# VectorE held during a pair of GpSimd gathers, and a threshold search cut into two interleaved halves

### Which function is being tuned?

```python
cap = int(CF * T / NE)                          # 1.2 * 1250 / 8 = 187
probs = softmax(xf @ gate_w.T + gate_b)
topw, topi = top_k(probs, 2)
routed = onehot(topi).sum(axis=1) > 0
wm = where(routed, w_te, -1.0)                  # 1250 tokens x 8 experts
sel_w, sel_idx = top_k(wm.T, cap)               # each expert's tokens
xg = xf[sel_idx]                                # gathered rows
h = gelu(einsum('ecd,edh->ech', xg, w1) + b1)
out = einsum('ech,ehd->ecd', h, w2) + b2
of = zeros((T, D)).at[sel_idx].add(out * sel_w)
```

### What does the change do?

VectorE waits, ahead of the last `first_lo` of weight piece 0, for a semaphore that GpSimd raises after the first `gather`. The search is written out in full, with the experts 0 to 3 and 4 to 7 as two halves; the bit constants come from a table that GpSimd fills early in the kernel.

```diff
+            for r in range(ROUNDS):
+                for j in range(3):
+                    last = g.memset(unit[:, r, j:j + 1], (j + 1) << (2 * (ROUNDS - 1 - r)))
+            last.then_inc(unit_made, 1)
...
             gather(0)
+            pool.sem_inc(first_gathered, 1)
...
             with pe.Fori(0, ROUNDS) as n:
                 pe.wait_ge(over_ready, n + 1)
-                mm(bank[0][0:TP, 0:3 * T * NE], ones_b[:], over[:, :, :].rearrange("p j f -> p (j f)"),
+                mm(bank[0][0:TP, 0:3 * T * EH], ones_b[:], over[:, 0].rearrange("p j f -> p (j f)"),
                    start=True, stop=True).then_inc(over_out, 1)
+                pe.wait_ge(over_ready2, n + 1)
+                mm(bank[4][0:TP, 0:3 * T * EH], ones_b[:], over[:, 1].rearrange("p j f -> p (j f)"),
+                   start=True, stop=True).then_inc(over_out2, 1)
...
+            class Half:
...
+                def compare(self, r):
+                    if r > 0:
+                        self.after("cand")
+                    s4 = [TP, 3, T, EH]
+                    v.tensor_tensor(self.over..., wm of the half, cand of the half, ALU.is_ge).then_inc(self.ready, 1)
...
+                def next_bits(self, r):
+                    self.after("thr")
+                    self.mark(v.tensor_tensor(next_cand[:, :, self.e], bc(unit[:, r + 1, :].unsqueeze(2), [TP, 3, EH]),
+                                              bc(thr[:, self.e].unsqueeze(1), [TP, 3, EH]), ALU.bitwise_or), "next")
+                def count(self, r):
+                    dve.wait_ge(self.out, r + 1)
+                    self.mark(v.tensor_reduce(n_over[:, :, self.e], ..., AX_X, ALU.add), "count")
...
+            for r in range(ROUNDS + 1):
+                if r < ROUNDS:
+                    lead.compare(r)
+                if r > 0:
+                    trail.count(r - 1)
+                if r < ROUNDS:
+                    lead.keep_bits(r)
+                if r > 0:
+                    trail.enough(r - 1)
+                if r < ROUNDS - 1:
+                    lead.next_bits(r)
+                if r > 0:
+                    trail.gained(r - 1)
+                if r < ROUNDS:
+                    lead.count(r)
+                if 0 < r < ROUNDS:
+                    trail.advance(r - 1)
+                if r < ROUNDS:
+                    lead.enough(r)
+                    trail.compare(r)
+                    lead.gained(r)
+                    trail.keep_bits(r)
+                    if r < ROUNDS - 1:
+                        lead.advance(r)
+                        trail.next_bits(r)
...
             first_lo(0, range(CH - 1))
             tokens(0, bank[6])
+            dve.wait_ge(first_gathered, 1)
             first_lo(0, (CH - 1,))
             slot_hot(2)
             tokens(1, bank[6])
```

More of the change, by code:

```diff
@@ L85, in gps_layer @@
     VALS = 5
+    ROUNDS, EH = 15, NE // 2
     HT = HID // P
@@ L128, in gps_layer @@
         join = keep("join", [VALS, 2])
+        unit = keep("unit", [TP, ROUNDS, 3], I32)
         graph = Region(nc, keep.at)
@@ L235, in gps_layer @@
         wm = moe("wm", flat)
-        bits = moe("bits", [TP, 3, NE], I32)
         thr = moe("thr", [TP, NE], I32)
-        next_bits = moe("next_bits", [TP, 3, NE], I32)
         cand = moe("cand", [TP, 3, NE], I32)
         next_cand = moe("next_cand", [TP, 3, NE], I32)
-        over = moe("over", [TP, 3, T * NE], BF16)
+        over = moe("over", [TP, 2, 3, T * EH], BF16)
         n_over = moe("n_over", [TP, 3, NE])
@@ L297, in gps_layer @@
         over_ready = sem("over_ready"); over_out = sem("over_out"); srch_step = sem("srch_step")
+        over_ready2 = sem("over_ready2"); over_out2 = sem("over_out2"); srch_step2 = sem("srch_step2"); unit_made = sem("unit_made")
         mask_ready = sem("mask_ready"); rank_out = sem("rank_out"); key_ready = sem("key_ready")
@@ L302, in gps_layer @@
         w_hi_ready = sem("w_hi_ready"); w_lo_ready = sem("w_lo_ready"); w_end_ready = sem("w_end_ready"); piece_out = sem("piece_out")
+        first_gathered = sem("first_gathered")
         xg_in = sem("xg_in"); xgT_out = sem("xgT_out"); x_hi_ready = sem("x_hi_ready"); x_lo_ready = sem("x_lo_ready")
@@ L306, in gps_layer @@
         y_out = sem("y_out"); y_ready = sem("y_ready"); y_stored = sem("y_stored")
-        EDGE_STEPS, EXP_AT, GEN_STEPS, SRCH, ROUNDS, ROUNDS_TURN = 8, 2, 9, 8, 15, 5
+        EDGE_STEPS, EXP_AT, GEN_STEPS = 8, 2, 9
         S_QKT, S_EDGE = 0, 2 * KD
@@ L1334, in _ @@
             v.memset(more[:], 0)
[L1335 to L1362, removed]
-                    with nc.allow_low_precision(reason="up to three times a power of two: exact as an integer"):
-                        link(v.tensor_reduce(more[:], grown[:, :, :].rearrange("p j e -> p e j"), AX_X, ALU.add))
-                    link(v.tensor_tensor(cand[:], next_cand[:], bc(more[:, :].unsqueeze(1), [TP, 3, NE]), ALU.bitwise_or))
@@ new lines, in _, with __init__, mark, after @@
+            dve.wait_ge(unit_made, 1)
+            st(v.tensor_copy(cand[:], bc(unit[:, 0, :].unsqueeze(2), [TP, 3, NE])))
+            class Half:
+                def __init__(self, name, own, ready, out, step):
+                    self.e, self.ready, self.out = own, ready, out
+                    self.over, self.counts = over[:, name], bank[4 * name]
+                    self.name, self.step, self.at, self.n = name, step, {}, 0
+                def mark(self, ins, what):
+                    self.n += 1
+                    ins.then_inc(self.step, 1)
+                    self.at[what] = self.n
+                def after(self, what):
+                    dve.wait_ge(self.step, self.at[what])
+                def compare(self, r):
+                    if r > 0:
+                        self.after("cand")
+                    s4 = [TP, 3, T, EH]
+                    v.tensor_tensor(self.over[:, :, :].rearrange("p j (t e) -> p j t e", e=EH), bc(tv(wm[:, :])[:, :, self.e].unsqueeze(1), s4),
+                                    bc(cand[:, :, self.e].bitcast(F32).unsqueeze(2), s4), ALU.is_ge).then_inc(self.ready, 1)
+                def keep_bits(self, r):
+                    if r > 0:
+                        self.after("more")
+                    self.mark(v.tensor_tensor(thr[:, self.e], thr[:, self.e], more[:, self.e], ALU.bitwise_or), "thr")
+                def next_bits(self, r):
[4 more added lines that the diff above has]
+                    dve.wait_ge(self.out, r + 1)
+                    self.mark(v.tensor_reduce(n_over[:, :, self.e], self.counts[0:TP, 0:3 * T * EH].rearrange("p (j t e) -> p j e t", j=3, t=T),
+                                              AX_X, ALU.add), "count")
+                def enough(self, r):
+                    self.after("count")
+                    self.mark(v.scalar_tensor_tensor(out=grown[:, :, self.e], in0=n_over[:, :, self.e], scalar=CAP - 0.5,
+                                                     in1=bc(unit[:, r, 0:1].unsqueeze(2), [TP, 3, EH]), op0=ALU.is_ge, op1=ALU.mult), "grown")
+                def gained(self, r):
+                    self.after("grown")
+                    with nc.allow_low_precision(reason="up to three times a power of two: exact as an integer"):
+                        self.mark(v.tensor_reduce(more[:, self.e], grown[:, :, self.e].rearrange("p j e -> p e j"), AX_X, ALU.add), "more")
+                def advance(self, r):
+                    self.after("more")
+                    self.after("next")
+                    self.mark(v.tensor_tensor(cand[:, :, self.e], next_cand[:, :, self.e], bc(more[:, self.e].unsqueeze(1), [TP, 3, EH]),
+                                              ALU.bitwise_or), "cand")
@@ new lines, in _ @@
+            lead = Half(0, slice(0, EH), over_ready, over_out, srch_step)
+            trail = Half(1, slice(EH, NE), over_ready2, over_out2, srch_step2)
+            for r in range(ROUNDS + 1):
[9 more added lines that the diff above has]
+                    lead.next_bits(r)
+                if r > 0:
+                    trail.gained(r - 1)
[11 more added lines that the diff above has]
+                        trail.next_bits(r)
@@ L1366, in _ @@
+            lead.after("more")
+            trail.after("more")
             st(v.tensor_tensor(thr[:], thr[:], more[:], ALU.bitwise_or))
```

### Where does the old version spend its time?

One profiled execution on the slowest core, in us unless ns is written; L12 is line 12 of the kernel. 1 busy time (PEld: TensorE's weight loads), 2 busy tenths in 40 slices (PEclk: granted clock), 3 DMA queues, 4 the chain that ended last, 5 costly groups with the idle time before them and its releaser, 6 DMA issues.

```text
span 764.6 us, 13927 instructions
## 1 busy us (share of the span) xinstructions
PE 672.3 (88%) x4497; PEld 604.0 (79%) x4497; DVE 589.8 (77%) x1118; ACT 337.5 (44%) x718; POOL 245.2 (32%) x195
## 2 busy tenths in 40 slices
PE   3999999999999999994225899999999999999993
PEld 3888888888888777773013889999999999999993
DVE  3699999999993755664876794979797988979761
ACT  2511111111124434333101665959585968777751
POOL 5300000000000000001004254585949585767661
PEclk9699999999999999997555899999999999999997
DMA  8700000000000101115105156586768677677712
GB/s 243 212 1 1 0 0 0 0 0 0 0 1 1 50 34 52 53 33 203 65 0 185 58 169 235 166 244 228 216 223 251 221 241 227 221 218 236 240 15 26
DMA packets 43933, 87.37 MB, mean 114 GB/s; under 512 B 2509, under 2 KB 2672, under 8 KB 43907
## 3 DMA queue, kind: packets, MB, share of 16 engines
q1 hardware_dynamic: 40367, 80.80, 32.5%
q0 software_dynamic: 3072, 6.13, 3.8%
q10 hardware_dynamic: 468, 0.10, 0.1%
HBM read 78.85 MB, written 8.18 MB: 114 GB/s over the span
## 4 chain that ended last, share of the span: by engine, by line
PE 54%; DVE 18%; issue 10%; DMA 7%; ACT 5%; POOL 4%; DVEq 2%; ACTq 0%; SPq 0%; POOLq 0%
PE bank L772 11%; PE bank L542 10%; PE bank L773 8%; PE bank L566 7%; DMA xg<-xn_rows,token 5%; PE bank L648 5%; DVE pre L1445 2%; PE bank L590 2%; PE bank L581 2%; ACT parts L982 2%; DVE hid L1420 2%; DVE parts L1407 2%; PE bank L518 2%; POOL parts L461 1%; POOL xg L447 1%
## 5 line engine op out<-in xcount | busy, mean ns | idle before, releaser
L982 ACT ACTIVATE parts<-raw 128x512 fp32r<-128x512 f32 x256 | 142.3, 618 | 33.2 <-PE bank L773 30.5
L772 PE MATMUL bank<-xgT,parts 128*128 128x376 f32 x512 | 151.6, 339 | 3.2 <-DVE pre L1445 1.8
L772 PE MATMUL bank<-hid,parts 128*128 128x376 f32 x512 | 151.9, 338 | 1.3 <-DVE pre L1445 1.3
L773 PE MATMUL bank<-xgT,parts 128*128 128x256 f32 x512 | 144.0, 281 | 0.0
L773 PE MATMUL bank<-hid,parts 128*128 128x256 f32 x512 | 143.8, 281 | 0.0
L1407 DVE TENSOR_TENSOR parts<-raw,parts 128x512 fp32r<-128x512 f32 x122 | 115.3, 967 | 13.4 <-ACT parts L982 13.4
L459 POOL TENSOR_TENSOR parts<-raw,parts 128x512 fp32r<-128x512 f32 x61 | 88.8, 1456 | 109.3 <-ACT parts L982 109.1
L542 PEld LDWEIGHTS bank<-key1h,src_w 128*128 128x128 bf16 x972 | 92.6, 99 | 18.4 <-issue 16.4
L542 PE MATMUL bank<-key1h,src_w 128*128 128x220 bf16 x972 | 104.2, 259 | 2.9 <-DVE A L1128 2.9
L424 POOL MEMSET lower_e<- 125x64 f32 x1 | 0.2, 156 | 326.5 <-DVE stats L1281 326.5
L772 PEld LDWEIGHTS bank<-xgT,parts 128*128 128x128 f32 x512 | 97.3, 190 | 4.1 <-DVE pre L1445 2.3
(11 more groups left out here) (246 smaller groups left out, 924.9 us busy)
## 6 DMA issues: line engine op xcount, KB each, us to landing
raw<-in_L_ffn_w_dram SPq DMA_DIRECT2D x64, 1024.0 KB, 5.2
out_dram<-X SPq DMA_DIRECT2D x10, 250.0 KB
xn_rows<-xn_t SPq DMA_DIRECT2D x10, 250.0 KB
X<-in_x_dram SPq DMA_DIRECT2D x1, 2240.0 KB
raw_qk<-in_L_mix_W_qkv_dram SPq DMA_DIRECT2D x1, 2048.0 KB, 8.4
raw_g<-in_L_gnn_W_dram SPq DMA_DIRECT2D x1, 1024.0 KB, 18.0
Wv<-in_L_mix_W_qkv_dram SPq DMA_DIRECT2D x1, 1024.0 KB, 21.0
Wo<-in_L_mix_W_out_dram SPq DMA_DIRECT2D x1, 1024.0 KB, 21.4
```

The source lines that it names most:

```text
L772: mm(ps[:, 0:2 * SLOTS], parts[:, slot, 0, row, cols], moving, start=start, stop=False, skip_group_check=True)
L773: return mm(ps[:, 0:WIDE], parts[:, slot, 1, row, cols], moving[:, 0:WIDE], start=False, stop=stop, skip_group_check=True)
L982: av(parts[:, c % WR, 0, j, :], raw[:, c % WR, j, :], ACT.Copy).then_inc(w_hi_ready, 1)
```

### How fast was the old version?

| what | value |
|---|---|
| time, median of 3 runs | 763.53 us (762.69 to 764.42) |
| the profiled execution: time, span | 766.34 us, 764.6 us |
| TensorE busy over the span | 672.3 us, 88% |
| VectorE busy over the span | 589.8 us, 77% |
| search, first comparison to last threshold update | 364.06 to 396.31 us |
| VectorE: expert 0's row numbers copied, next operation starts | 405.25 us, 405.33 us |
| first of expert 0's two gathers on GpSimd | 406.33 us, 1.77 us long |
| VectorE: idle before the copy of expert 1's row numbers | 1.08 us |
| fourth `slot_rows` starts, its row numbers are copied | 411.83 us, 414.84 us |
| VectorE idle before the low part of the gathered rows | 6.73 us |
| clock granted to TensorE, 400 to 425 us | 0.50 |
| TensorE busy, 448 to 470 us | all of it |

### What was expected?

No throughput bound ahead of the experts: a serial chain of search, slots, gather and transposes sets the end, then TensorE is full. 763.5 - 4.0 (search) - 2.7 (gather) = 756.8 us, range 753.5 to 760.8.

### Faster or slower?

Change in run time: -1.0%.

| | before | after |
|---|---|---|
| time, median of 7 runs of each on one chip | 764.42 us | 756.95 us |
| ratio, 95% interval | | 0.9897 (0.9873 to 0.992) |
| the profiled execution: time, span | 766.34, 764.6 us | 755.48, 753.8 us |
| routing weights ready, to the first one-hot table | 363.37 to 400.94: 37.57 us | 361.87 to 394.85: 32.98 us |
| first one-hot table, to the transposes of expert 0's rows | 400.94 to 420.27: 19.33 us | 394.85 to 408.81: 13.96 us |

The two profiled executions differ by 10.8 us. They were 1.5 us apart when the routing weights were ready, before the change acts; after that the search stage is 4.6 us shorter, the gather stage 5.4 us, and the part behind it 0.7 us longer. That makes 9.3 us in this one pair; the medians say 7.5 us.

The account below looks back on a forecast made before the run.

Parts of the forecast that it names:

- the gather's term: Gather stage: transposes start behind the fourth slot row, at 417.5 us against 420.27, a gain of 2.7 us.
- Serial chain, then a full TensorE: Last layer norm to experts: a serial chain sets the end; TensorE is full afterwards, so chain savings come off the end.
- A round of the search: Search in two halves: a round takes 1.83 us instead of 2.14; fourteen rounds give back 4.3 us, gain 4.0.
- the rival: Search: fourteen operations each wait out the one before, 2.9 us a round, 772 us in all; slower given 0.05.
- The length of the pause: VectorE around expert 0's gathers: goes on at about 409.1 us instead of 405.3, 3.8 us later.
- The long gather is VectorE's doing: Second gather on GpSimd: 6.71 us while VectorE worked, 0.96 later; with VectorE still, both done near 408.9 instead of 415.1.

Follow-up runs that it names:

- The run that was meant to start in the gap between expert 0's gathers: Changed kernel, pause kept, weight piece 1's low parts straight after it, four tiny VectorE fills ahead of them: 759.21 us, ratio 0.9905.

### Why was the prediction right in its result and wrong in one step?

The kernel went from 764.42 to 756.95 us, ratio 0.9897 (0.9873 to 0.992); 756.8 had been forecast, as 4.0 us from the search and 2.7 from the gather. Two causes make the gain. The search in two interleaved halves shortens its stage by 4.6 us in the trace (37.57 to 32.98 us from the routing weights to the first one-hot table). The pause shortens the stage from there to the transposes by 5.4 us (19.33 to 13.96), because GpSimd's second gather takes 1.49 us instead of 6.71. Alone, the search gave 2.4 us of time and the pause 4.5; together 7.5. That the total lies 0.15 us from the forecast is partly luck: the gather's term was half of what its stage gave, but the medians differ by only 7.5 us where the two profiled executions differ by 9.3 behind the routing weights, and the median of 3 runs that the forecast started from lies 0.9 us below that of 7.

**Serial chain, then a full TensorE: right.** What the stages ahead of the experts lost came off the end, all but 0.7 us: from the transposes to the end it took 344.99 us instead of 344.33. The products of the first expert started at the half clock in both kernels (granted 0.50, that is 1.2 GHz, from 400 to 425 us before the change and from 395 to 415 us after it), and the full one came 4.88 us after the first of them instead of 4.34; whether that is all of the 0.7 us was not tried, and in the traces of kernels with a part of the change or another order of work this stretch took from 344.8 to 346.5 us.

**A round of the search: right.** Comparison, reduce and product of a half were estimated at 0.28, 0.28 and 0.36 us and measured the same; the round at 1.83 us measured 1.78, against 2.14. The waits of one half were filled with the other's steps, so the rival, in which each of fourteen operations waits out the one before at 2.9 us a round, did not come about.

**The length of the pause: wrong, and the gather's term of 2.7 us with it.** The forecast let VectorE stand still until both gathers were done, 3.8 us. The trace has it wait 1.25 us: the semaphore behind the gathers in GpSimd's program lets it go on 0.33 us after the first one starts, 1.1 us ahead of the second. The 1.25 us cost next to nothing, since VectorE had waited 1.08 us for expert 1's row numbers anyway; from the first table to expert 3's row numbers it took 14.06 us instead of 13.90. The reasoning behind the term held: the transposes stand behind the fourth slot row, and a pause that lasted until the gathered rows had landed, 4.4 us longer, made them 4.4 us later and the kernel 762.19 us (ratio to before 0.9946, against 0.9897). It was the pause itself that was mis-sized; the term measures 5.4 us.

**The long gather is VectorE's doing: right, though not as thought.** Holding the weight loads back until the gathers had landed left the second gather at 6.71 us, so their traffic isn't the cause. But VectorE need not stand still for it. With the pause, gathers of 0.99 to 1.49 us ran under VectorE's work. Without it, five subtractions and two tables that VectorE began 1.0 us ahead of the first gather held that one for 5.32 us, to 1.02 us behind the end of the run. For the first gather the order of the start decides: 5.32 us where VectorE's run began ahead of it, 1.16 us with the same order of work where the pause let GpSimd begin first. In the kernel before, VectorE began its run in the 0.3 us between the two gathers, 0.17 us ahead of the second, and GpSimd got through 0.86 us after the run's last operation. The short pause moves the run's start behind that of the first gather. The Trainium skill, in "SBUF — State Buffer", section "Who interferes with whom", says that a VectorE instruction with two inputs in SBUF contends with a GpSimd instruction that reads SBUF, and "Issue order, not op shape, decides who blocks." On the order the first gather agrees (5.32 us against 1.16). The traces differ on how long: the same page of the Trainium skill, in "Summary: rules for kernel authors", has the second one to issue blocked until the first finishes, and here the gather waited through an unbroken run of nine operations and a small copy, 6.0 us, none longer than 1.15.

**Left open.** Why a gather passes under a run of VectorE that is already going was not settled. The second gathers of 0.99 to 1.49 us did, where the run began during the first. So did expert 1's pair in the kernel before (timeline):

```profile
453.29 3.47 DVE L1407 TENSOR_TENSOR parts<-raw,parts 128x512 fp32r<-128x512 f32 x2
454.48 1.73 POOL L461 TENSOR_TENSOR parts<-raw,parts 128x512 fp32r<-128x512 f32 x1
...
456.37 1.22 POOL L447 DMA_INDIRECT xg<-xn_rows,token  x1 [0.16 <-issue]
...
457.82 1.28 DVE L1407 TENSOR_TENSOR parts<-raw,parts 128x512 fp32r<-128x512 f32 x2
457.89 1.43 POOL L447 DMA_INDIRECT xg<-xn_rows,token  x1 [0.30 <-issue]
```

VectorE worked there without a break from 453.29 to 459.10, 3.1 us ahead of the pair, and the first gather still took 1.22 us. That VectorE began first is thus not enough for a hold. What is different there is that GpSimd had subtractions of its own up to 0.16 us before; whether that is the reason was not tried. The run that was meant to start in the gap between expert 0's gathers began 0.3 us too early. Nor is it known why in the changed kernel the second gather takes 1.49 us and ends 0.86 us behind VectorE's third one-hot table, with the run going on, while it takes 1.02 under subtractions.

**The parts add up at the end, not stage by stage.** In time 2.4 and 4.5 us make 6.9, against 7.5 together, within the intervals. In the traces, one of each kernel, the search alone gained 4.6 us in its stage, but the gathered rows then took 6.1 us from the end of the gather to the transposes instead of 5.2. With the weight loads held back it was 3.0 us, so those loads slow the landing, and holding them back without any pause brought the kernel to 761.47 us, against 763.38 with the search alone; the pause takes this wait off the path altogether, as the rows are there before the fourth slot row is.

### What carries over to other kernels?

Where a small gather of GpSimd is on the critical path, look at what VectorE starts ahead of it: a run that begins first can hold the gather to its end. Letting GpSimd start first gave here at least as much as the halved search (the pause alone 4.5 us, the search alone 2.4). A pause was not the only way: with the halved search, no pause and the one-hot tables made ahead of the low parts the kernel took 757.29 us (ratio to before 0.9883, against 0.9897 with the pause). A semaphore raised behind gathers in GpSimd's program does not tell that they are done: here VectorE went on 1.1 us before the second had begun, so read the length of such a pause off the trace. And before pricing a pause, look for the wait that it replaces.

### What did the runs show of the hardware that was not expected?

A held gather ended 0.86 to 0.87 us (the second of a pair) or 1.02 us (the first) behind VectorE's last operation, in runs from 1.14 to 6.0 us long; that is nearly as long as these gathers take unheld, 0.98 to 1.02 and 1.16 us. The semaphore increment that stands behind two gathers in GpSimd's program released VectorE 0.33 us after the first began. The end of a gather in the profile is not the landing of its rows: 2.3 us lay between with VectorE still and no weight load under way; with loads it was 5.2 to 6.1 us to the transposes that waited for the rows. The Trainium skill, in "Perfetto Trace Analysis", section "DMA Instruction — SWDGE (GPSIMD)", has that end as the moment when the descriptors are written, and not when the data have moved; the 2.3 us agree.
